# A pause behind every eight transfers of GpSimd's token scatter

## The diff under test

GpSimd waits for what it has scattered at tiles 4, 8 and 12.

Ahead of every fourth tile but the first, GpSimd waits until all transfers issued so far have landed. Each tile has two transfers, so there are three waits, behind 8, 16 and 24 transfers. The later gather stays as it is.

```diff
@@ -415,6 +415,8 @@
     BREAK = SU * GB - SU // 4
     WIDE = COUNT_AT + 3
 
+    BURST = 4
+
     def hidden_pair(n):
 
         if n < WIDE or n >= BREAK:
@@ -706,6 +708,8 @@
         pool.wait_ge(placed, 1)
         pool.wait_ge(xs_zeroed, 16 * NS)
         for n in range(NT):
+            if n and n % BURST == 0:
+                pool.wait_ge(scattered, 16 * TOP * n)
             for k in range(TOP):
                 g.indirect_dma_start(out=xs_dram, out_offset=bass.IndirectOffsetOnAxis(ap=posi[:, n, k:k + 1], axis=0),
                                      in_=xf[:, n, :], in_offset=None).then_inc(scattered, 16)
```

## The program it belongs to

```python
def _L0_ffn_ref(x, ...):
    shared_out = _swiglu(x, shared_w1, shared_w2, shared_w3)     # 256 -> 1024 -> 256
    scores = jax.nn.sigmoid(x @ router_w)                        # 16 experts
    _, top_idx = jax.lax.top_k(scores + expert_bias, 2)
    gates = ...                                                  # scores of the two chosen, else 0
    # every expert on every token, weighed by its gate
    acc = acc + _swiglu(xf, w1[e], w2[e], w3[e]) * g[e][:, None]
    return shared_out + acc
```

## The kernel as it stood

| | |
|---|---|
| time, median of 3 (range) | 852.02 us (850.69 to 852.81) |
| the profiled execution's own time | 855.23 us |
| its span | 853.5 us |
| TensorE matmul busy | 812.2 us (95%) |
| GpSimd busy | 327.1 us (38%) |
| mean granted clock of TensorE | 0.985 |
| scatter's 32 transfers, issued | 584.2 to 625.0 us |
| granted clock, 584 to 626, 626 to 640, 640 to 660 us | 0.92, 0.63, 1.00 |

### One profiled run, no edit

How to read it: one execution, slowest core, us unless ns; L and a number is a source line. 1 busy time by engine, 2 the same in 40 slices (tenths; PEclk the granted TensorE clock), 3 DMA queues, 4 the chain that set the end, 5 groups by cost and what they waited for, 6 DMA issues and landing times.

```text
span 853.5 us, 12969 instructions
## 1 busy us (share of the span) xinstructions
PE 812.2 (95%) x4354; PEld 495.1 (58%) x4355; DVE 485.0 (57%) x905; ACT 341.1 (40%) x652; POOL 327.1 (38%) x252
## 2 busy tenths in 40 slices
PE   8999988999999999999999999999869999999987
PEld 5444344555455454555454557655536999999544
DVE  4887767866766767676772576655012333333334
ACT  3555363555656565655555311121001333333100
POOL 3000053465666656565648643204720000000463
PEclk9999999999999999999999999999969999999998
DMA  3106500000000000000020020962410222232243
GB/s 112 38 26 208 193 1 1 14 13 13 13 14 14 13 2 14 14 13 13 14 75 13 25 61 26 292 215 92 167 62 6 88 92 92 89 95 74 83 139 92
DMA packets 54116, 55.98 MB, mean 66 GB/s; under 512 B 10666, under 2 KB 49204, under 8 KB 54068
## 3 DMA queue, kind: packets, MB, share of 16 engines
q1 hardware_dynamic: 50980, 46.96, 17.7%
q0 software_dynamic: 3072, 8.39, 3.0%
q10 hardware_dynamic: 16, 0.00, 0.0%
HBM read 36.60 MB, written 18.67 MB: 65 GB/s over the span
## 4 chain that ended last, share of the span: by engine, by line
PE 84%; ACT 4%; another core or an unknown queue 3%; DVE 3%; issue 3%; POOL 2%; DVEq 1%; POOLq 0%; ACTq 0%
PE bank L910 14%; PE bank L1058 12%; PE bank L884 11%; PE bank L1121 10%; PE bank L758 9%; PE bank L1073 6%; PE bank L838 5%; PE bank L1130 5%; PE bank L893 3%; ACT prob L1234 3%; PE bank L964 2%; PE bank L822 2%; PE bank L919 2%; PE bank L1111 1%
## 5 line engine op out<-in xcount | busy, mean ns | idle before, releaser
L1234 ACT ACTIVATE prob<-bank,zero 128x512 f32<-128x512 f32 x256 | 158.7, 691 | 104.2 <-PE bank L893 103.7
L1442 DVE TENSOR_REDUCE mx<-bank 128x1 f32<-128x512 f32 x256 | 164.3, 685 | 55.7 <-PE bank L838 55.3
L678 POOL TENSOR_TENSOR acc<-acc,prob 128x1024 f32<-128x1024 f32 x64 | 152.1, 2377 | 26.3 <-ACT prob L1234 19.1
L910 PE MATMUL bank<-prob,vn 128*64 128x512 f32 x576 | 134.2, 601 | 0.6 <-DVE on L1507 0.6
L1058 PE MATMUL bank<-xfT,w12s 128*128 128x512 f32 x256 | 119.9, 610 | 11.3 <-issue 9.4
L720 POOL DMA_INDIRECT slot_result<-slot_results,posi x32 | 30.5, 953 | 188.2 <-DMA slot_results<-yo 169.5
L1121 PE MATMUL bank<-xsT,w_slot 128*128 128x128 f32 x752 | 91.9, 275 | 1.0 <-ACT xsT L1323 1.0
L1121 PEld LDWEIGHTS bank<-xsT,w_slot 128*128 128x128 f32 x752 | 89.2, 191 | 6.0 <-ACT xsT L1323 1.6
L1058 PEld LDWEIGHTS bank<-xfT,w12s 128*128 128x128 f32 x256 | 49.7, 196 | 64.3 <-issue 60.8
L684 POOL TENSOR_TENSOR acc<-acc,tail 128x1024 f32<-128x1024 f32 x16 | 38.1, 2382 | 111.1 <-DVE tail L1490 111.1
L1313 ACT ACTIVATE hidden_units<-bank 128x512 f32<-128x512 f32 x32 | 18.9, 597 | 152.4 <-PE bank L1058 114.3
(11 more groups left out here) (171 smaller groups left out, 1103.6 us busy)
## 6 DMA issues: line engine op xcount, KB each, us to landing
w12r<-in_L_ffn_routed_w SPq DMA_DIRECT2D x32, 256.0 KB
slot_rows<-zrow SPq DMA_DIRECT2D x47, 128.0 KB, 1.9
xsl<-slot_rows SPq DMA_DIRECT2D x47, 128.0 KB
slot_results<-yo SPq DMA_DIRECT2D x47, 128.0 KB, 1.7
w3r<-in_L_ffn_routed_w SPq DMA_DIRECT2D x16, 256.0 KB
rec<-row_sum_reciprocals SPq DMA_DIRECT2D x28, 128.0 KB, 2.9
xin<-in_x SPq DMA_DIRECT2D x16, 128.0 KB, 2.0
w12s<-in_L_ffn_shared_w SPq DMA_DIRECT2D x2, 1024.0 KB, 6.6
```

The source lines that it names most:

```text
L678: g.tensor_tensor(acc[:, m % 2, :, :], acc[:, m % 2, :, :], prob[:, (n + kt) % PROBS, :, :], ALU.add).then_inc(summed, 1)
L910: last = mm_(bank[O_BANK][rows, :], vn[:, kt, b, (2 * j + h) * DH:(2 * j + h + 1) * DH], prob[:, n % PROBS, h, :], start=(kt == 0), stop=( ...
L1234: a(prob[:, n % PROBS, h, :], bank[2 * (n % 2) + h][:, :], ACT.Exp, bias=bias).then_inc(probs_ready, 1)
L1442: v.tensor_reduce(mx[:, h, t, c:c + 1], ring_bank(u)[:, :], AX.X, ALU.max).then_inc(ring_used, 1)
```

## Expected

TensorE was taken to set the end around the scatter, where it stands still. 852.0 less 15.0 us for the stall gave 837.0, plus 1.5 us for an incomplete cure 838.5 us, range 834.0 to 857.0.

## On the chip

The kernel now needs 1.6% less time.

The kernel with the pauses takes 838.87 us (median of 4, 837.81 to 839.21) against 852.32 us before (median of 4, 850.69 to 852.81). The ratio is 0.9844, 95% interval 0.983 to 0.9859. The profiled execution took 838.75 us against 855.23 us; that one of before is slower than all the timed ones, so the two traces stand 16.5 us apart and the medians 13.45 us.

The account below looks back on a forecast made before the run.

Parts of the forecast that it names:

- The stall costs about 15 us: Around the scatter, TensorE's next piece, due at about 620.9, begins at 635.96, so 15.0 us are lost.
- a stall not wholly cured: Around the scatter, 1.5 us added to the forecast for a stall that the first gap doesn't wholly cure.
- The pauses stay off TensorE's path: Scatter lands 5 to 7 us later, at about 633, first slot two or three us later; TensorE reaches slots at 640.0.
- Late instructions, fetched by the transfer engines that the scatter keeps supplied: Suspected cause of the 15.0 us TensorE stall around the scatter; gaps without scatter traffic should let the fetches through.
- A gap of some 2 us: At the pauses, rival: such a gap is too short for a fetch; 857 us; slower by over 0.3% had chance 0.20.

## Afterwards

### Why the time was right and the mechanism wrong

**The stall costs about 15 us: right, if a little low.** The prediction read the loss from TensorE's timeline, a piece due at 620.9 that began at 635.96. With the pauses TensorE reached the slot tiles at 638.64 instead of 655.04 us in the trace, where it had put 640.0. The scatter began 0.3 us earlier in that trace, so the stall was worth some 16 us there. Most of the missing 1 us is that the piece which the prediction counted from, at 615.74, was itself late: two pieces of 5.16 us behind 609.73 would have ended at 620.05. Some 2 us of the loss are the clock, which fell to 0.50 (1.2 GHz) from 619.2 to 636.2, after the slow stretch had begun: the first `down` behind the stall took 3.54 instead of 1.73 us.

**838.87 us measured against 838.5: partly luck.** The prediction took off 15.0 us and added 1.5 us for a stall not wholly cured, but no increment was late with the pauses, so that term had no cause. The medians stand only 13.45 us apart where the traces show 16.5, as the profiled execution of before was 2.9 us above its median. The low reading, the needless 1.5 us and the slow trace cancel.

**The pauses stay off TensorE's path: right.** It put 5 to 7 us on the scatter's end; GpSimd stood 3.92 + 1.69 + 1.70 = 7.3 us, and the first slot load went out at 632.5 instead of 626.5 us. What it costs when the scatter does end too late was seen with a drain behind every two transfers: no hold at all, but TensorE stood 23.5 us for the first slot and the time was 863.1 us.

**"Late instructions, fetched by the transfer engines that the scatter keeps supplied": wrong.** This step failed. In the kernel before no instruction packet came from 585.5 us until the engines had recovered, and the one that came later, at 633 us before and 617 us after, moved with TensorE's own progress. The Trainium skill ("Runtime: NRT & Kernel Launch", instruction fetch mechanics) has the sequencer fetch the next 16 KiB page while it executes the current one; the trace agrees as far as it shows, with single packets of 16 KB. What was late is TensorE's semaphore increments. Two pieces ended at 608.17 and 613.33 us, and the silus that wait for them started together at 629.75 us, where ScalarE otherwise starts 0.04 us behind TensorE. VectorE waited for ScalarE and for a third late increment, and TensorE could go on only at 632.4 us, behind VectorE's addition. Meanwhile, from 615.0 us on, TensorE's own instructions came only every 0.7 or 1.4 us; why is open. With the pauses none of this is seen, and the granted clock is 1.00 in the whole stretch.

**The main cause**, then: in these recorded executions the scatter as one unbroken run of transfers holds back TensorE's semaphore increments, in the kernel before until some 3 us after the scatter's end, and pauses that come early and often enough keep them on time. Runs of eight with gaps of 1.7 us or more show no late increment (838.87 us), nor do runs of two (863.1 us, for the other reason). With one pause behind the first eight, increments were late again from some 16 us into the remaining run of 24, and the time was 843.65 us. With one pause behind sixteen the hold had already begun, 0.71 us at first, a 1.69 us gap didn't end it, TensorE stood 12.88 us for VectorE, and the time was 852.67 us. With the weight loads moved behind the scatter, so that nothing collides with it, increments were held by 18.0 us and the time was 852.31 us, a ratio of 1.0003 (0.9993 to 1.0013). So it is neither the collision nor a shortage of transfer bandwidth, of which the scatter alone used 27%.

**"A gap of some 2 us": right only for gaps that come early.** The prediction counted on a gap of that length to let through what is stuck, wherever it comes. The single run with one gap of 1.69 us behind sixteen transfers took 852.67 us, with the hold longer behind the gap than ahead of it: the gap must come before the hold builds up.

**What is open.** Whether the number of unbroken transfers, their rate or the time counts: the two attempts to slow the rate without gaps gave a gap behind each pair in one and hardly a lower rate (1.28 instead of 1.26 us) in the other. Where the increments wait is open too. The Trainium skill ("Perfetto Trace Analysis", Tensor Engine Instruction) says that the end of a matmul in a profile is estimated, and that acknowledgement by PSUM and propagation of the semaphore lie behind it; no trace here tells those two apart.

The recording of the executions is itself a candidate that no run rules out. Each execution here was recorded, and the record has its largest holes where most time was lost to the hold. Each transfer adds 16 to the scatter's semaphore, 512 in all; of these updates the traces of the four kernels at 851 to 853 us hold 113 to 142, those of the three faster ones 187 to 225, and that with a gap behind every two transfers, where no increment was late, 490. This fits engines that have to wait for the record as well as it fits a record that suffers from the same cause, and so it isn't shown whether the hold, and with it the gain, exists where no events are recorded.

### What to carry to other kernels

When an engine waits for something that the profile can't name, lay the end of the instruction that increments its semaphore beside its start: a distance far over the usual one (here 21.6 us against 0.04) means a late increment, not a slow engine. A long run of indirect transfers can slow engines that don't touch its data; break it early and in short runs, and time the kernel without a recording too, where that can be had. Count first how late the run may end before its readers stand: here the first slot could have been loaded some 10 us ahead of its tile once the stall was gone, and the three pauses used 6. One kernel, which kept at most four transfers in flight, reached 836.9 us in a single run with increments still held, because the hold came when nothing hung on it any more.

### What was not expected of the hardware

- With one pause behind sixteen transfers TensorE's increments were 2.0 and then 8.2 us late, while ScalarE's between them reached VectorE in 0.03 us.
- In the kernel before, the held increments were released together: three within 0.25 us, 21.6, 16.6 and 14.6 us after the ends of their matmuls.
- The hold begins between some 14 and 24 us into an unbroken run of indirect transfers, one in 1.26 us: no increment was late up to 14.3 us, the first late ones were seen at 16.0 us, and in the kernel before one at 18.8 us was still on time and the next, at 23.9 us, was not. The stretch of 594 to 602 us with no other queue active shows the transfer engines at 27%.
- In the stall of the kernel before, TensorE's weight loads and matmuls start 0.70 or 1.40 us apart. In the kernel with small clears behind every transfer GpSimd's clears do so too, at 618.87 and 619.57 and at 621.67 and 622.37 us, so the stall is not TensorE's alone.
- With a clear and a drain behind two indirect transfers GpSimd issued the next one 2.27 us later instead of 0.30, so that each pair took 4.5 us instead of 2.5; small clears without a drain cost 0.02 us per transfer. In that last kernel GpSimd's own issues came 2.71 and 2.13 us apart at 617.78 and 620.49 us, in the midst of the hold:

```profile
617.78 0.97 POOL L710 DMA_INDIRECT slot_rows<-xf,posi  x1 [0.16 <-issue]
620.49 0.97 POOL L710 DMA_INDIRECT slot_rows<-xf,posi  x1 [0.82 <-issue]
622.62 0.96 POOL L710 DMA_INDIRECT slot_rows<-xf,posi  x1 [0.16 <-issue]
```
